# Attention values: four heads over half the queries in every slot, instead of over all queries in every second slot

## The diff under test

The step's four matmuls are cut by queries: `x` = 0 covers the first 256 columns of each head and is issued in the even slot, `x` = 1 the other 256 in the odd slot. They now stand behind the maxima matmuls of their slot. The waits for `pv_done` count two halves a step. There are 16 instructions a step at line 2190 instead of 8, since the trace shows two for each such matmul.

```diff
@@ ScalarE
                     if p >= PBUF:
-                        a.wait_ge(pv_done, (p - PBUF) // 2 + 1)
+                        a.wait_ge(pv_done, (p - PBUF) // 2 * 2 + 2)
@@
-                    a.wait_ge(pv_done, n * AT)
+                    a.wait_ge(pv_done, n * 2 * AT)
@@ TensorE
-            def with_values(step):
+            def with_values(step, x):
@@
                 for j in range(4):
                     head = quad * 4 + j
-                    ins = T.matmul(PO[32 * j:32 * j + VW, :],
+                    at = j % 2 * GROUP + x * 256
+                    ins = T.matmul(PO[32 * j:32 * j + VW, x * 256:(x + 1) * 256],
                                    VS[b][:, kt, head * VW:(head + 1) * VW],
-                                   PB[(2 * step + j // 2) % PBUF][:, j % 2 * GROUP:
-                                                                  (j % 2 + 1) * GROUP],
-                                   start=(kt == 0), stop=(kt == AT - 1))
+                                   PB[(2 * step + j // 2) % PBUF][:, at:at + 256],
+                                   start=(kt == 0 and x == 0), stop=(kt == AT - 1 and x == 1))
                 ins.then_inc(pv_done, 1)
@@ the loop over slots
                     scores(p)
-                if p % 2 and VLAG <= p < SLOTS_ALL + VLAG:
-                    with_values((p - VLAG) // 2)
                 if p + MLEAD < MTILES * BATCH * QUADS:
                     maxima(p + MLEAD)
+                if VLAG <= p < SLOTS_ALL + VLAG:
+                    with_values((p - VLAG) // 2, p % 2)
```

## What the kernel has to compute

```python
x = x + _layernorm(_L1_attn_ref(_layernorm(x, axis=-1), ...), axis=-1)

# inside _L1_attn_ref: b=4, t=1024, d=256, h=16 heads of hd=16
q = (x @ wq + bq).reshape(b, t, h, hd).transpose(0, 2, 1, 3)
k = (x @ wk + bk).reshape(b, t, h, hd).transpose(0, 2, 1, 3)
v = (x @ wv + bv).reshape(b, t, h, hd).transpose(0, 2, 1, 3)
scores = jnp.einsum('bhqd,bhkd->bhqk', q, k) * SCALE
probs = jax.nn.softmax(scores, axis=-1)
attn = jnp.einsum('bhqk,bhkd->bhqd', probs, v)
attn = attn.transpose(0, 2, 1, 3).reshape(b, t, d)
return attn @ wo + bo
```

## Baseline

| quantity | value |
| --- | --- |
| median of 3 runs | 3051.15 us (3027.15 to 3051.3) |
| the profiled execution | 3023.24 us |
| its span in the trace | 3021.5 us |
| TensorE matmuls busy | 2463.9 us, 82% |
| VectorE busy | 1505.1 us, 50% |
| ScalarE busy | 1119.6 us, 37% |
| values matmuls (L2190) | first 1503.2 us, last 2308.4 us from the start |

### Its profile

How to read it: one execution, slowest core, us unless ns; L and a number is a source line. 1 busy time by engine, 2 the same in 40 slices (tenths; PEclk the granted TensorE clock), 3 DMA queues, 4 the chain that set the end, 5 groups by cost and what they waited for, 6 DMA issues and landing times. The chain is left out here.

```text
span 3021.5 us, 38411 instructions
## 1 busy us (share of the span) xinstructions
PE 2463.9 (82%) x11680; PEld 1438.4 (48%) x11705; DVE 1505.1 (50%) x3211; ACT 1119.6 (37%) x1859; POOL 772.9 (26%) x994
## 2 busy tenths in 40 slices
PE   7999999999769899137999999999996507999990
PEld 4666656666635677124533333333322504666650
DVE  4545445444631233656688788788751501222226
ACT  3323333333212121223467667666675101111112
POOL 2333323333243233233300110110203172111112
PEclk9999999999689999668999999999998558999995
DMA  8920000000221222417212112121100421111114
GB/s 221 175 1 0 0 0 0 0 0 0 58 74 54 67 87 87 135 61 156 109 23 43 22 28 38 22 43 22 22 2 8 163 98 54 45 45 45 45 45 167
DMA packets 136082, 171.34 MB, mean 57 GB/s; under 512 B 37944, under 2 KB 107928, under 8 KB 135960
## 3 DMA queue, kind: packets, MB, share of 16 engines
q1 hardware_dynamic: 122936, 134.48, 19.7%
q0 software_dynamic: 13056, 35.73, 3.3%
HBM read 92.24 MB, written 78.00 MB: 56 GB/s over the span
## 5 line engine op out<-in xcount | busy, mean ns | idle before, releaser
L1952 DVE TENSOR_REDUCE at_M<-at_MRING 128x1 f32<-128x512 f32 x1024 | 640.5, 683 | 205.3 <-PE at_MRING L2161 204.7
L2068 ACT ACTIVATE at_PB<-at_RING 128x1024 f32<-128x1024 f32 x512 | 518.3, 1024 | 205.4 <-PE at_RING L2174 198.6
L2161 PE MATMUL at_MRING<-at_KS,at_QS 48*128 48x512 f32 x1024 | 347.2, 482 | 79.4 <-DVE at_M L1952 59.1
L2161 PEld LDWEIGHTS at_MRING<-at_KS,at_QS 48*128 48x128 f32 x1024 | 140.2, 187 | 398.5 <-DVE at_M L1952 336.8
L2174 PE MATMUL at_RING<-at_QS,at_KS 49*128 49x512 f32 x1024 | 283.0, 450 | 17.0 <-ACT at_PB L2068 10.1
L2190 PE MATMUL at_PO<-at_PB,at_VS 128*17 128x512 f32 x2048 | 277.1, 614 | 0.2
L1319 ACT ACTIVATE ex_SG<-ex_PGA 128x176 f32<-128x176 f32 (+1 forms) x146 | 66.7, 457 | 527.1 <-PE ex_PGA L1369 527.1
L1342 DVE TENSOR_TENSOR ex_HH<-ex_SG,ex_PUP 128x176 f32<-128x176 f32 (+1 forms) x146 | 74.7, 512 | 365.9 <-PE ex_PUP L1369 365.9
L1369 PE MATMUL ex_PGA<-moe_WU,ex_XT 128*128 x584 | 203.2, 471 | 18.0 <-issue 10.2
L1409 PE MATMUL ex_PY<-moe_WD,ex_HT 128*128 (+1 forms) x864 | 211.0, 380 | 0.0
L1369 PE MATMUL ex_PUP<-moe_WU,ex_XT 128*128 x584 | 194.3, 456 | 0.0
(11 more groups left out here) (258 smaller groups left out, 3975.6 us busy)
## 6 DMA issues: line engine op xcount, KB each, us to landing
ex_XG<-routed_rows SPq DMA_DIRECT2D x160, 128.5 KB, 2.1
routed_rows<-mb_EMPTY SPq DMA_DIRECT2D x80, 256.0 KB, 8.0
cb_GY<-expert_rows SPq DMA_DIRECT2D x32, 512.0 KB, 5.0
at_QS<-qk_rows SPq DMA_DIRECT2D x96, 128.0 KB, 4.4
at_KS<-qk_rows SPq DMA_DIRECT2D x96, 128.0 KB, 7.1
qk_rows<-at_HI SPq DMA_DIRECT2D x16, 512.0 KB
qk_rows<-at_LO SPq DMA_DIRECT2D x16, 512.0 KB
moe_WU<-in_up SPq DMA_DIRECT2D x8, 1024.0 KB
```

The source lines that it names most:

```text
L1952: V.tensor_reduce(M2[q % 2][:, e, pair, qt, half:half + 1], MRING[u % NM][:, :], AX.X, ALU.max).then_inc(m_read, 1)
L2068: A.activation(PB[p % PBUF][:, :], take("S", p)[:, :], ACT.Exp, scale=SCALE).then_inc(ring_read, 1)
L2161: T.matmul(mput("M", w, e)[:, :], QS[rows, 2 * quad + pair, qt * P:(qt + 1) * P], KS[rows, 2 * quad + pair, half * GROUP:(half + 1) * GROU ...
```

## A guess before measuring

No engine was taken as full, TensorE being nearest to the limit. Removing 0.22 us of wait and adding 0.12 us nets 0.10 us over 226 steps, 23 us, giving 3028 us, range 2990 to 3068.

## On the chip

Run time went down by 3.3%.

The changed kernel took 2950.47 us (median of 4, 2937.86 to 2950.71) against 3051.23 us (median of 4, 3027.15 to 3059.61) for the kernel before: a ratio of 0.9672, 95% interval 0.9612 to 0.9732, so faster by 2.7 to 3.9%. The profiled executions differ by less, 3021.5 against 2948.9 us of span, 72.6 us. The kernel before scatters by some 30 us from one execution to the next. In two later sets its median was 3028.63 us (19 executions) and 3028.8 us (six, with a seventh of 3072.4 us in a slower state left out). The traces explain the 73 us.

What follows compares the result with a forecast made beforehand.

Steps and rivals of the forecast that it cites:

- its work is 2.62 us: Attention loop, TensorE: a plain step of 2.92 us less a 0.30 us wait leaves 2.62 us of work.
- most of the 0.28 us wait, say 0.22: Attention loop: half bursts behind the maxima remove about 0.22 of TensorE's 0.28 us wait for VectorE a step.
- The added cost, taken as 0.12 us: Values matmuls: sixteen instructions of 256 columns for eight of 512 add 0.12 us a step, estimated between nothing and 0.22.
- the 0.13 that was forecast: Values burst, forecast for a follow-up run: two half bursts of 0.556 us replace one of 0.98, 0.13 us more a step.
- 0.10 us and 23: Attention loop: net gain of 0.10 us a step over the 226 steps that still have maxima, 23 us.
- the steps with other work: Attention loop: output projections, transposes and ring waits stay as they are.
- The last 60 slots, without maxima: End of the attention loop: the last 30 steps may lose a few microseconds, the first half reading the preceding slot's exponential.
- The rival: Attention loop: added starts cost 0.3 us or more a step, TensorE limits, about 3077 us; chance slower over 1%: 0.19.

Runs made afterwards that it cites:

- the cut alone: Against the kernel before: each step's values matmuls cut into two halves, both kept in the odd slot ahead of the maxima; 3029.98 us against 3028.63, ratio 0.9984.
- the order alone: Against the kernel before: whole 512-column bursts stay in the odd slots but are issued behind the maxima matmuls; 3018.61 us against 3028.63, ratio 0.9954.

## Review

### Why the prediction was wrong in size

The main cause of the gain: in the kernel before, a plain step (two slots, with no transpose or output projection between them) was a closed loop of 2.92 us, in which neither TensorE nor VectorE was full. All values matmuls of the step ran as one burst and held TensorE 0.98 us. The first reduce of the maxima behind it started 0.54 us after their matmuls. The last of four maxima matmuls got the buffer of that one reduce 0.74 us later, as the ring has three. Then 0.66 us of matmuls led to the next burst. With half the values in each slot, two maxima at a time meet three buffers, the loop is open, and the step is 2.50 us, close to TensorE's own 2.43 and to four reduces at 0.61. Shown by one cut: with whole bursts and a reduce that reads half its columns, the plain step fell to 2.65 us, by 0.27 us, one reduce's saving (reduces then follow each other every 0.34 us and not every 0.61) though VectorE was then idle for 1.23 us of it, and the kernel took 2946.5 us against 3028.6, some 20 us of which go with a higher granted clock. A fourth buffer in the ring, which should open the loop too, was not tried.

Point by point:

- The prediction was 3028 us, 23 below the 3051 us of the kernel before; measured were 2950.5 us, 101 below. The direction and the mechanism were named rightly: VectorE runs dry during the burst, then gets four maxima for three buffers, and TensorE waits.
- The step that failed is "its work is 2.62 us". It took the 2.92 us step and subtracted only the 0.30 us that the profile marks as idle before a matmul. But the gap between the starts of the third and the fourth maxima matmul was 0.70 us, and the lone matmul that filled 0.40 of it would have shared that time with its partner. Pairs that follow each other hold TensorE 0.24 us each, and 0.33 beside a burst. TensorE's own work with whole bursts is then some 0.98 + 0.33 + 0.24 + 0.24 + 0.33 = 2.12 us, an estimate from these gaps, as no run showed a whole step of this kind without a wait. The slack was some 0.80 us a plain step.
- So the term "most of the 0.28 us wait, say 0.22" was mis-sized: 0.80 us were removed, 0.31 paid for the second break and 0.07 left to VectorE, which gives the 0.42 us from 2.92 to 2.50.
- The added cost, taken as 0.12 us for more matmul instructions, was too small and for another reason. The values of a step held TensorE 1.11 us in two halves where they had held it 0.98, which is the 0.13 that was forecast, but the pairs lost some 0.18 us more, as each slot's two pairs now stand between half bursts at 0.33 us each. With both halves together in the old slot the kernel took 3030.0 us against 3028.6, so the additional matmuls cost nothing, and the additional changes between kinds of matmul cost all.
- Over all steps with maxima the average fell from 3.26 to 2.91 us, times 226 is 79 us, where the prediction had 0.10 us and 23. It left the steps with other work as they are; at the higher clock they gained as much as the average plain step (2.93 to 2.59 us): 3.44 to 3.10 with transposes, 4.15 to 3.78 with an output projection.
- The last 60 slots, without maxima, lost a few microseconds as forecast: an average of 1.20 us a slot before and 1.26 after, 3.7 us.
- The rival, that the starts make TensorE the limit at 0.3 us or more a step, named a price that the change did pay, some 0.31 us for the break and not for the starts; it did not end slower, since the slack was larger. The kernel did end slower with the cut made by heads: the values then held TensorE 0.97 us in every slot and the kernel took 3112.6 us.
- Of the measured 101 us the traces explain 73. In other sets the kernel before ran from 3021 to 3058 us, longer the lower its average granted clock (0.910 to 0.894). At the 0.905 that the changed kernel was granted it took 3028.6 to 3030.2 us, which leaves a gain of some 79 us.

The order of the change (maxima ahead of values) is the lesser part. Whole bursts behind the maxima took 3018.6 us against 3028.6; half bursts ahead of the maxima took 2983.5 against 3028.8. Neither part alone gives the 2950.5 us of both together: the order brings 10 us with whole bursts and 33 with half bursts.

### What to carry to other kernels

Where two engines pass buffers and neither is full, add up one round of the loop from start times (work, time until the reader can start, reading and freeing, next work) and see whether the sum is the step; if it is, the price of the loop is the step less the work of the busiest engine, here some 0.80 us, and not the idle time that the profile writes beside an instruction, here 0.30 us. A long burst between uses of a small ring belongs in pieces between them, cut along the dimension that keeps all parallel groups of the array at work. Count the cost of such a cut by the number of breaks (here some 0.31 us for one more in each step) and not by the number of instructions.

### What the runs showed of the hardware that was not expected

- Twice the matmul instructions at half the columns cost nothing when they stand together: 0.99 us for sixteen of 256 columns, 0.98 for eight of 512.
- A pair of 512-column matmuls holds TensorE 0.24 us when it follows a pair and another follows, and 0.33 us beside the values, so a change between the two kinds of matmul costs on both of its sides.
- The granted clock falls to its lower level, 1.2 GHz, in short stretches of the loop that are not the same in every kernel. In the profiled executions, between 1700 and 2210 us, they sum to 20 us in the kernel before and in the changed one, 27 us with the cut alone, 58 us with the order alone, 41 us with half bursts ahead of the maxima, and none with the cut by heads or with short reduces. In the changed kernel values that held TensorE 0.56 us held it 0.99 us there. The scatter of executions goes with the average granted clock: the order alone took 3003.75 to 3008.21 us in four executions at 0.911 to 0.913 and 3032.01 to 3032.86 us in four at 0.901. What decides when such a stretch begins stays open.
